# Linear attention in a four-layer kernel: both rounds unrolled and interleaved, the positive part of the softplus made on VectorE instead of ScalarE

## The diff under test

The loop of two rounds becomes straight code in which each buffer exists once for either round. TensorE does transposes and projections of round 0, those of round 1, then the head sums and the output projection of round 0, and those of round 1. The magnitude of q and k is still made by ScalarE; for the positive part VectorE reads the projection from PSUM, scales and biases it (`shift`), and one later instruction takes its maximum with 0 and adds the logarithm. The denominator of the second place is now summed by TensorE in one bank (q1 k0 + q1 k1) instead of being added by VectorE from a copy that ScalarE made. The bias of the output projection is added to the residual by VectorE ahead of time instead of by a second matmul each. Exactly four chunks are normalised instead of six.

```diff
@@ -1269,22 +1269,28 @@
 class Linear:
-    SEMS = LN_SEMS + (" act scale_raw scale_ready proj_done abs_done softplus_raw value_ready products_ready sums_done"
-                      " sum_copied heads_ready out_done out_used")
+    SEMS = ("dve scale_raw scale_ready var_ready rstd_ready normed_ready normed_T_done normed_T_ready proj_done abs_done exp_done"
+            " shifted log_done value_ready products_ready sums_done sums_used inverted heads_ready out_done bias_added out_used")
     def __init__(self, K, name):
         self.K, self.S = K, semaphores(K.sem, name, self.SEMS)
     @staticmethod
     def buffers(K):
-        def chunks(n):
...
-        K.a_sum, K.a_inv, K.a_den, K.a_num, K.a_num2, K.a_out = chunks(1), chunks(2), chunks(1), chunks(2), chunks(1), chunks(2)
+        def halves(n):
+            return K.scratch(2 * n * CHUNK).rearrange("p (j i n) -> p j i n", j=2, i=n)
+        K.a_xn, K.a_xT = halves(2), halves(2)
+        K.a_abs, K.a_feat = halves(4), halves(4)
+        K.a_value, K.a_prod, K.a_inv, K.a_num = halves(2), halves(3), halves(2), halves(2)
+        K.a_stats = K.scratch(CHUNKS * CT * 6).rearrange("p (c t s) -> p c t s", c=CHUNKS, t=CT)
+        K.a_moments = K.scratch(CHUNKS * CT * 2).rearrange("p (c t s) -> p c t s", c=CHUNKS, t=CT)
+        K.a_var, K.a_rstd = (K.scratch(CHUNKS * CT).rearrange("p (c t) -> p c t", c=CHUNKS) for _ in range(2))
         K.a_scale = K.scratch(1)
         K.a_bias = K.scratch(2)
         K.a_ebeta = K.scratch(1)
@@ -1293,133 +1299,222 @@
         pass
     def gpsimd(self, pool):
-        loop(pool, CHUNKS + 2, lambda k: ln_rstd(self.K, self.S, pool, k))
+        K, S, nc = self.K, self.S, self.K.nc
+        for n in range(CHUNKS):
+            pool.wait_ge(S.var_ready, n + 1)
+            nc.gpsimd.tensor_tensor(K.a_rstd[:, n], K.a_var[:, n], K.half[:, :], ALU.pow).then_inc(S.rstd_ready, 1)
     def tensor(self, pe):
         K, S, nc = self.K, self.S, self.K.nc
-        pe.sem_inc(S.normed_used, 2)
         pe.wait_ge(K.s_load["linear"], 16)
-        def body(j):
+        def transpose(j):
             for i in range(2):
                 pe.wait_ge(S.normed_ready, 2 * j + i + 1)
+                if j:
+                    pe.wait_ge(S.normed_T_ready, i + 1)
                 for t in range(CT):
-                    m = nc.tensor.transpose(K.bank[i][:, t * P:(t + 1) * P], K.a_normed[i][:, t * P:(t + 1) * P], K.w.ident)
...
-            pe.wait_ge(S.heads_ready, j + 1)
+                    m = nc.tensor.transpose(K.bank[i][:, t * P:(t + 1) * P], K.a_xn[:, j, i, t * P:(t + 1) * P], K.w.ident)
+                m.then_inc(S.normed_T_done, 1)
+        def project(j):
+            for n, (w, i) in enumerate(((K.w.a_q, 0), (K.w.a_k, 0), (K.w.a_q, 1), (K.w.a_k, 1), (K.w.a_v, 0), (K.w.a_v, 1))):
+                pe.wait_ge(S.normed_T_ready, 2 * j + i + 1)
+                if j and n < 4:
+                    pe.wait_ge(S.abs_done, n + 1)
+                    pe.wait_ge(S.shifted, n + 1)
+                elif j:
+                    pe.wait_ge(S.value_ready, n - 3)
+                nc.tensor.matmul(K.bank[2 + n], w, K.a_xT[:, j, i, :], start=True, stop=True).then_inc(S.proj_done, 1)
+        def sums(j):
+            pe.wait_ge(S.normed_T_ready, 4)
+            if j:
+                pe.wait_ge(S.inverted, 2)
+                pe.wait_ge(S.sums_used, 3)
+            for n, (bank, parts) in enumerate(((0, (0,)), (1, (1, 2)), (2, (1,)), (3, (2,)))):
+                pe.wait_ge(S.products_ready, 3 * j + (1, 3, 3, 3)[n])
+                if not j and n >= 2:
+                    pe.wait_ge(S.abs_done, 4 + n - 1)
+                    pe.wait_ge(S.shifted, 4 + n - 1)
+                for p in parts:
+                    m = nc.tensor.matmul(K.bank[bank], K.w.a_heads, K.a_prod[:, j, p, :], start=(p == parts[0]), stop=(p == parts[-1]))
+                m.then_inc(S.sums_done, 1)
+        def out(j):
             for i in range(2):
+                pe.wait_ge(S.heads_ready, 2 * j + i + 1)
+                if j:
+                    pe.wait_ge(S.out_used, i + 1)
+                else:
+                    pe.wait_ge(S.abs_done, 8)
+                    pe.wait_ge(S.shifted, 8)
                 for t in range(CT):
-                    out = K.bank[5 + i][:, t * P:(t + 1) * P]
...
-        loop(pe, 2, body)
+                    m = nc.tensor.matmul(K.bank[4 + i][:, t * P:(t + 1) * P], K.a_num[:, j, i, t * P:(t + 1) * P], K.w.a_o, start=True, stop=True)
+                m.then_inc(S.out_done, 1)
+        transpose(0)
+        project(0)
+        transpose(1)
+        project(1)
+        sums(0)
+        out(0)
+        sums(1)
+        out(1)
     def scalar(self, act):
         K, S, nc = self.K, self.S, self.K.nc
-        ch = Chain(act, S.act)
         act.wait_ge(K.s_load["linear"], 16)
         nc.scalar.activation(K.a_ebeta, K.w.a_beta, ACT.Exp, scale=-1.0).then_inc(S.scale_raw, 1)
-        act.wait_ge(S.scale_ready, 1)
-
-        def body(j):
+        def normed_T(j):
             for i in range(2):
-                act.wait_ge(S.normed_used, 2 * j + i + 3)
-                nc.scalar.activation(K.a_xT[:, i, :], K.bank[i], ACT.Copy).then_inc(S.normed_T_ready, 1)
+                act.wait_ge(S.normed_T_done, 2 * j + i + 1)
+                nc.scalar.activation(K.a_xT[:, j, i, :], K.bank[i], ACT.Copy).then_inc(S.normed_T_ready, 1)
+        def magnitudes(j):
             for n in range(4):
-
                 act.wait_ge(S.proj_done, 6 * j + n + 1)
-                bias = K.a_bias[:, n // 2:n // 2 + 1]
-                ch(nc.scalar.activation(K.a_abs[:, n, :], K.bank[2 + n], ACT.Abs, scale=K.a_scale, bias=bias))
-                nc.scalar.activation(K.a_relu[:, n, :], K.bank[2 + n], ACT.Relu, scale=K.a_scale, bias=bias)
-            ch.settle()
+                nc.scalar.activation(K.a_abs[:, j, n, :], K.bank[2 + n], ACT.Abs, scale=K.a_scale, bias=K.a_bias[:, n % 2:n % 2 + 1])\
+                    .then_inc(S.abs_done, 1)
+        def exponentials(j):
             for n in range(4):
-                ch(nc.scalar.activation(K.a_abs[:, n, :], K.a_abs[:, n, :], ACT.Exp, scale=-1.0))
-            ch.settle()
+                act.wait_ge(S.abs_done, 4 * j + n + 1)
+                nc.scalar.activation(K.a_abs[:, j, n, :], K.a_abs[:, j, n, :], ACT.Exp, scale=-1.0).then_inc(S.exp_done, 1)
+        def logs(j):
             for n in range(4):
-                nc.scalar.activation(K.a_log[:, n, :], K.a_abs[:, n, :], ACT.Ln, bias=1.0).then_inc(S.softplus_raw, 1)
+                act.wait_ge(S.exp_done, 4 * j + n + 1)
+                nc.scalar.activation(K.a_abs[:, j, n, :], K.a_abs[:, j, n, :], ACT.Ln, bias=1.0).then_inc(S.log_done, 1)
+        def values(j):
             for i in range(2):
                 act.wait_ge(S.proj_done, 6 * j + 5 + i)
-                nc.scalar.activation(K.a_value[:, i, :], K.bank[6 + i], ACT.Identity, bias=K.w.a_bv).then_inc(S.value_ready, 1)
...
-        loop(act, 2, body, ch, 8)
+                nc.scalar.activation(K.a_value[:, j, i, :], K.bank[6 + i], ACT.Identity, bias=K.w.a_bv).then_inc(S.value_ready, 1)
+        normed_T(0)
+        act.wait_ge(S.scale_ready, 1)
+        magnitudes(0)
+        values(0)
+        exponentials(0)
+        normed_T(1)
+        logs(0)
+        magnitudes(1)
+        values(1)
+        exponentials(1)
+        logs(1)
     def vector(self, dve):
         K, S, nc = self.K, self.S, self.K.nc
         ch = Chain(dve, S.dve)
+        tt = nc.vector.tensor_tensor
         mul = lambda out, a, b: nc.vector.tensor_tensor(out, a, b, ALU.mult)
-        dve.sem_inc(S.out_used, 1)
+        chunk = lambda n: n // 2 + 2 * (n % 2)
+        def stats(n):
+            for t in range(CT):
+                ch(nc.vector.bn_stats(K.a_stats[:, n, t, :], K.x_tile(chunk(n), t)))
+            ch.settle()
+            for t in range(CT):
+                ch(nc.vector.bn_aggr(K.a_moments[:, n, t, :], K.a_stats[:, n, t, :]))
+            ch.settle()
+            nc.vector.tensor_scalar(K.a_var[:, n], K.a_moments[:, n, :, 1], EPS, None, ALU.add).then_inc(S.var_ready, 1)
+        def normalise(n):
+            dve.wait_ge(S.rstd_ready, n + 1)
+            for t in range(CT):
+                m = nc.vector.tensor_scalar(K.a_xn[:, n // 2, n % 2, t * P:(t + 1) * P], K.x_tile(chunk(n), t), K.a_moments[:, n, t, 0:1],
+                                            K.a_rstd[:, n, t:t + 1], ALU.subtract, ALU.mult)
+            m.then_inc(S.normed_ready, 1)
+        def shift(j, n):
+            dve.wait_ge(S.abs_done, 4 * j + n + 1)
+            nc.vector.tensor_scalar(K.a_feat[:, j, n, :], K.bank[2 + n], K.a_scale, K.a_bias[:, n % 2:n % 2 + 1], ALU.mult, ALU.add)\
+                .then_inc(S.shifted, 1)
+        def softplus(j, n):
+            dve.wait_ge(S.log_done, 4 * j + n + 1)
+            dve.wait_ge(S.shifted, 4 * j + n + 1)
```

(90 more changed lines are left out.)

## The program it belongs to

```python
x = x + 0.5 * _L1_ffn_ref(_layernorm(x, axis=-1), ...)          # "routed1"
x = x + _L1_attn_ref(_layernorm(x, axis=-1), L1_attn_beta, ...) # "linear"
x = x + 0.5 * _L1_ffn_ref(_layernorm(x, axis=-1), ...)          # "routed2"

def _L1_attn_ref(x, beta, Wq, bq, Wk, bk, Wv, bv, Wo, bo):
    s, b, d = x.shape            # here 2, 1024, 128
    h, dh = (16, 8)
    def proj(W, bias):
        y = x @ W.T + bias
        return y.reshape(s, b, h, dh).transpose(1, 2, 0, 3)
    q = proj(Wq, bq)
    k = proj(Wk, bk)
    v = proj(Wv, bv)
    scale = math.sqrt(dh) * jnp.exp(beta)[None, :, None, None]
    q = jax.nn.softplus(q / scale)
    k = jax.nn.softplus(k / scale)
    kv = jnp.cumsum(k[..., :, None] * v[..., None, :], axis=2)
    kn = jnp.cumsum(k, axis=2)
    num = jnp.einsum('bhsk,bhskv->bhsv', q, kv)
    den = jnp.einsum('bhsk,bhsk->bhs', q, kn)
    out = num / den[..., None]
    out = out.transpose(2, 0, 1, 3).reshape(s, b, d)
    return out @ Wo.T + bo
```

## Where the time went without the edit

| | before |
|---|---|
| median of 3 runs | 2228.6 us |
| profiled execution | 2233.79 us |
| its span in the profile | 2232.0 us |
| mean granted clock of TensorE | 0.849 |
| PE busy | 1662.2 us (74%) |
| PE weight load busy | 1042.0 us (47%) |
| DVE busy | 1278.7 us (57%) |
| ACT busy | 918.1 us (41%) |
| POOL busy | 289.7 us (13%) |
| DMA | 59.76 MB, mean 27 GB/s |

### Its profile

One profiled execution on the slowest core, in us unless ns is written; L12 is line 12 of the kernel. 1 busy time (PEld: TensorE's weight loads), 2 busy tenths in 40 slices (PEclk: granted clock), 3 DMA queues, 4 the chain that ended last, 5 costly groups with the idle time before them and its releaser, 6 DMA issues. The chain is left out here.

```text
span 2232.0 us, 29962 instructions
## 1 busy us (share of the span) xinstructions
PE 1662.2 (74%) x9515; PEld 1042.0 (47%) x9515; DVE 1278.7 (57%) x2857; ACT 918.1 (41%) x2009; POOL 289.7 (13%) x332
## 2 busy tenths in 40 slices
PE   4884899995883884578844487784567598999967
PEld 3883688874881542244533355463334121222224
DVE  5334545555333555445577676686755686878813
ACT  1661344431661333223211155361122276878862
POOL 3332000003332000000000000000002021222120
PEclk9996999995896997579966798897777598999988
DMA  8320000000320000000000000000000312220000
GB/s 328 98 59 16 1 1 1 1 1 12 100 57 18 0 0 0 0 1 0 0 0 0 0 1 1 0 0 0 0 0 28 99 37 72 53 52 7 2 1 19
DMA packets 47110, 59.76 MB, mean 27 GB/s; under 512 B 4688, under 2 KB 41616, under 8 KB 44688
## 3 DMA queue, kind: packets, MB, share of 16 engines
q1 hardware_dynamic: 42896, 49.87, 7.6%
q0 software_dynamic: 4096, 8.40, 1.3%
HBM read 34.33 MB, written 17.63 MB: 23 GB/s over the span
## 5 line engine op out<-in xcount | busy, mean ns | idle before, releaser
L2545 DVE TENSOR_REDUCE scratch<-psum 128x1 f32<-128x1024 f32 x256 | 300.5, 1219 | 86.0 <-PE psum L2368 86.0
L2505 ACT ACTIVATE scratch<-psum 128x512 f32<-128x512 f32 x512 | 273.0, 599 | 68.1 <-PE psum L2396 67.2
L141 POOL TENSOR_TENSOR ln_rstd<-ln_var_eps,minus_half 128x4 f32<-128x4 f32 x48 | 50.1, 1044 | 1065.0 <-DVE ln_var_eps L132 968.8
L2396 PE MATMUL psum<-w_moe,scratch 75*128 75x512 bf16 x512 | 165.0, 395 | 12.9 <-DMA w_moe<-dense_max 9.1
L159 PE MATMUL psum<-w_const,normed 128*128 128x128 f32 x136 | 30.8, 368 | 191.0 <-DVE normed L1464 99.6
L2409 PE MATMUL psum<-scratch 128*32 128x512 f32 x1024 | 139.9, 619 | 0.7 <-ACT scratch L2505 0.7
L2396 PEld LDWEIGHTS psum<-w_moe,scratch 75*128 75x128 bf16 x512 | 39.9, 98 | 186.4 <-ACT scratch L2505 128.1
L420 ACT ACTIVATE scratch<-psum,w_moe 128x128 f32<-128x128 f32 x368 | 105.5, 369 | 41.9 <-PE psum L347 41.7
L159 PEld LDWEIGHTS psum<-w_const,normed 128*128 128x128 f32 x136 | 20.9, 186 | 203.7 <-DVE normed L1464 95.5
L169 ACT ACTIVATE normed_T<-psum 128x512 f32<-128x512 f32 x32 | 19.1, 596 | 229.6 <-PE psum L159 229.6
L2367 PE MATMUL psum<-scratch,w_moe 64*128 64x512 bf16 x256 | 91.9, 413 | 24.9 <-DVE scratch L2545 13.0
(11 more groups left out here) (347 smaller groups left out, 3603.9 us busy)
## 6 DMA issues: line engine op xcount, KB each, us to landing
moe_out<-scratch SPq DMA_DIRECT2D x8, 512.0 KB, 3.8
dense_parts<-scratch SPq DMA_DIRECT2D x8, 384.0 KB, 3.6
w_moe<-dense_parts SPq DMA_DIRECT2D x16, 192.0 KB
scratch<-dense_parts SPq DMA_DIRECT2D x16, 192.0 KB
moe_slots<-residual SPq DMA_DIRECT2D x2, 1472.0 KB, 15.2
w_window<-in_window SPq DMA_DIRECT2D x1, 2372.5 KB, 14.6
w_routed<-in_routed SPq DMA_DIRECT2D x1, 2248.0 KB, 18.9
w_moe<-in_moe SPq DMA_DIRECT2D x1, 2133.0 KB, 9.3
```

Of the source, the lines that this page charges most:

```text
L2396: nc.tensor.matmul(K.bank[4 + e % 3], K.e_key[rows, n, h, kt * P:(kt + 1) * P], K.e_query[rows, n, h, half * CHUNK:(half + 1) * CHUNK], st ...
L2505: nc.scalar.activation(K.e_prob[:, g % 2, h, :], K.bank[4 + (QUAD * g + h) % 3], ACT.Exp, scale=E_D ** -0.5)\
L2545: nc.vector.tensor_reduce(K.e_max[:, w % 2, column:column + 1], K.psum[:, 2 * (at % 2) * CHUNK:2 * (at % 2 + 1) * CHUNK], AXX, ALU.max, ne ...
```

## Timing with the edit

The kernel now needs 2.3% less time.

The changed kernel takes 2178.5 us, the median of 4 runs (2175.66 to 2183.79), against 2229.6 us before (4 runs, 2228.57 to 2230.88). The ratio is 0.9773, with a 95% interval of 0.9753 to 0.9794: 51 us, or 2.3%, faster. The forecast was 2188 us in a range of 2178 to 2201, so the direction was right and the gain of 40.6 us was too small by 10.

The account below looks back on a forecast made before the run. The prediction took the linear stage as a serial chain bounded by VectorE's work and waits: 50 + 17 = 67 us instead of 107.6, so 2228.6 - 40.6 = 2188 us, in a range from 2178 to 2201 us.

Parts of the forecast that it names:

- It was a serial chain with no full engine: Linear stage, 107.6 us: PE busy 53, VectorE 48, ScalarE 32 us; VectorE waits 27.3 us for logarithms, 23.7 for output projection.
- VectorE's work stays near 50 us: Linear stage: VectorE's 48 us, less 5 for normalisations and 1.4 for additions, plus 8.3 for shifts and bias additions.
- The eight evictions: VectorE in the linear stage: eight added shifts, which read projections from PSUM, at about 0.69 us each.
- VectorE still waits 17 us: Linear stage after the change: VectorE's remaining waits, 17 us in all, added to 50 us of work.
- The walk: Linear stage's new order with old durations: VectorE waits 2 us at start, 7 logarithms, 3 first projection, 2 sums, 3 last.
- The second round's projections were to hide only in part: Linear stage: round-two projections, 840 ns a pass, hide partly behind the first round's softplus; the rest is within the 17 us.
- The bias matmuls are half of each wait for the output projection: Linear stage: PE loses the bias matmuls, 12.7 us busy and in effect half of each output projection wait.
- VectorE in place of ScalarE for the positive part: Linear stage: ScalarE loses eight positive parts, VectorE gains eight shifts at about 0.69 us; no separate gain given.
- The clock as the rival: Rival set for a follow-up run: low TensorE clock on the linear stage's chain, some 20 us of stage; no chance given.
- The feared loss of clock behind the stage: Routed block and stages after: TensorE's clock granted later, losing 52 us, kernel 2240 us; chance of slower 0.03.

## Looking back

### Why the prediction was right in direction and range, and 10 us short in size

**The cause, measured.** The kernel is 51 us faster (ratio 0.9773, 0.9753 to 0.9794) because VectorE, the engine with the most work in the linear attention that cannot be shortened, stopped waiting: its idle time in the stage fell from 59.7 to 6.5 us at nearly the same busy time (47.9 and 50.3 us), and the stage from 107.6 to 56.7 us. No single part did it. Taken one after the other, the stage measured 107.6 us before; 88.9 us with the bias added by VectorE instead of a second matmul; 85.5 us with the next normalisation also moved ahead of the wait for the logarithms; 68.6 us for the changed kernel with its two rounds one after the other; and 56.7 us with the rounds overlapped. So 18.7 us are the bias matmul, 3.4 us the place of the normalisation, 16.9 us the finer handing over inside a round, and 11.9 us the overlap of the rounds.

Each length is from one trace; the medians of the same kernels lie 20.3, 22.3, 36.1 and 51.1 us below the kernel before, which bears out the steps within 3 us, but does not by itself tell the 3.4 us from nothing. The steps depend on their order.

The 16.9 us come from a bundle of edits of which none was run alone, and how they share it is read from traces and not tested; the traces show VectorE's waits for the head sums and the output projection at 5.3 + 3.9 us a round without those edits, and at 1.0 + 1.6 us in round 0 and about 0.1 + 1.6 us in round 1 with them, some 14 us less in both rounds together, as each head sum is used when it is there and half of the output projection runs under the second reciprocal. Another 4.1 us are at the start of the stage, where VectorE takes the statistics of both chunks before it normalises either, and so no longer waits 1.12 us for GpSimd's inverse root behind each; 1.8 us of it are given back between the end of round 0 and the second round's first logarithm (13.5 us instead of 11.7).

**It was a serial chain with no full engine: right.** PE was busy 53 us, VectorE 48 and ScalarE 32 us of the 107.6 us stage, and VectorE waited 51 us for logarithms and output projections. Those two waits are 4.6 us now. A third one stood at nothing in the forecast: VectorE waited for GpSimd's inverse root once for each of six chunks, 1.12 us each and 6.7 us in all, and in the changed kernel not at all.

**VectorE's work stays near 50 us: right.** It measured 50.3 us. The eight evictions, forecast at 0.69 us, have a mean of 0.81 us in the group's row, but a row of four of them spans 2.96 us, so their share of the stage is near 0.75 us each.

**VectorE still waits 17 us: wrong, it was 6.5 us, and this term is the 10 us that the gain was short.** The walk put 7 us on the first logarithms (1.5 measured), 3 us on either output projection's second half (1.56 each), 2 us on the second round's head sums (no wait in the trace) and 2 us on the start (1.0); gaps too small to be waits make up the other 0.9 us. The term that was mis-sized most is the wait for the first logarithms, 5.5 of the 10.5 us.

With 15.3 us of VectorE's work ahead of them, the walk has the first logarithm used about 24 us into the stage. It was used 18.1 us into it, and 22.5 us in the kernel before. Of the 4.4 us between these two, 3.7 are gained ahead of the projections, which start 6.4 us into the stage instead of 10.2, for the most part because VectorE no longer waits for GpSimd between the statistics and the normalisation of each chunk. Only 0.7 us are gained from there on (11.7 us instead of 12.3): ScalarE makes no positive parts, but now reads v out of PSUM and copies the next transposes ahead of the logarithms.

The second half of an output projection is eight passes in 2.07 us at a granted clock of 0.50, the same level as before, so it is the missing one-row matmuls that make this wait 1.56 us and not 3. The first of the second round's head sums ran at 0.50 too, two passes in 2.05 us, but it starts with the first product, while VectorE makes the others. The second round's projections were to hide only in part; they took 5.42 us instead of 7.60, and VectorE had no wait before its first read of them, so they hid wholly.

The clock has a smaller part in the miss. The twelve passes of round 0 took 5.92 us at 0.87 instead of 8.48 at 0.63, and those of round 1 took 2.2 us less at 1.00 than at 0.71; an estimate from these is that a forecast with the old durations is too long by 4.8 us at most. How the walk came to each of its waits is not on record, so the rest of the 10.5 us is known by where it lay and not by how it was mis-sized.

**The bias matmuls are half of each wait for the output projection: wrong, they were two thirds and more.** For the second matmuls, which add the bias in one row each, the forecast went by their count. With the bias added by VectorE in the kernel before, a round's output projection fell from 11.6 to 3.74 us, the stage lost 18.7 us and the kernel took 2208.2 us instead of 2228.6. This is the largest single part, and the count of matmuls does not explain it. With the same number of matmuls, but with the bias matmul made 128 rows high instead of one, the stage lost 14.9 us and the kernel took 2215.1 us. Two things show in that trace. A pair of passes comes every 0.43 us instead of 0.72 at the same clock of 0.50, and the next weight load starts 0.41 us before the recorded end of the matmuls ahead of it instead of 0.07 us; and the granted clock rises from 0.50 (1.2 GHz) to 1.00 (2.4 GHz) within the projection, where it stayed at 0.50 for all 11.58 us before. The Trainium skill, in "TensorE: Matmul & The Clock Gate", section "LDWEIGHTS (loading the stationary operand)", has the load's time depend on its columns and not on its height; the trace agrees for the load alone, 308 ns for one row and 310 ns for 128. The same page's "Step-by-step: what each phase is for" has TensorE pull a weight load ahead of running matmuls where row groups don't conflict or the background buffer is free; at a clock of 0.50 the rows show the load pulled well ahead between full-height tiles, by 0.41 us, and hardly, by 0.07 us, between a one-row and a full one. Which of its two conditions fails here is not shown. Both effects count: where TensorE came to the one-row projection with a granted clock of 0.98, two passes took 0.42 us, so an estimate for all 32 passes at that clock is 6.7 us, against 11.6 us at 0.50 and some 3.6 us for full-height passes at 1.00 (two every 0.22 us).

**VectorE in place of ScalarE for the positive part: the prediction priced no gain for this move by itself, and there was none.** With the positive part put back on ScalarE in the changed kernel, the time was 2178.8 us against 2178.5, and the stage 1.5 us longer.

**The clock as the rival.** With TensorE kept busy in the waits of the kernel before, the mean granted clock of the stage rose from 0.61 to 0.82 and the time stayed (ratio 0.9991, 0.998 to 1.0003). The extra work did not keep the clock up where the chain runs: the output projection began 3.6 us after the last added matmul at 0.98 and went on at 0.50, with TensorE busy throughout. So this does not rule out that a clock held high on the chain would have given a part of the gain. How much of the changed kernel's gain would be left at the old clock stays open; no run held everything else and changed only the clock on the chain. The feared loss of clock behind the stage did not come: 0.79 in the 290 us behind it, 0.78 before.

**The range.** Its lower end of 2178 us was given without working, and the median of 2178.5 us is inside it by 0.5 us, with two of four runs outside. That the range held is luck; the direction and most of the mechanism are not.

### What to carry to other kernels

A chain between engines is shortened by handing over the smallest piece that the next engine can use (one head sum, one half of the output), and by giving the engine with the most unavoidable work whatever is independent for its waits; overlapping whole rounds was only 12 of the 51 us here. Look for one-row matmuls that add a bias: between full tiles they cost more than their share, and the same bias as a full-height matmul, or as one addition in a wait of another engine, gave 15 to 19 us of 107.6. When an order is rewritten, put down for each wait when its data will be ready and when the engine will ask for it: here the first logarithms came 6 us earlier than forecast, more than the clock can explain. Price TensorE at either clock too, and let the range hold both ends.

### What the runs showed of the hardware that was not expected

- One-row matmuls (1x128 weights) alternating with full ones take 0.36 us a pass at a granted clock of 0.50, and 0.21 us at 0.98. With both of full height a pass takes 0.21 us at 0.50 and 0.11 us at 1.00. Without the bias passes a full one takes 0.23 us (3.74 us for 16, at 0.53).
- With one-row matmuls in every second place the granted clock stayed at 0.50 for 11.58 us of unbroken work. In another run it went from 0.98 to 0.50 within such a projection and stayed there for 8.60 us, TensorE busy for all of them; 3.6 us of idle time lay ahead of that projection, so what made it fall is not shown. With full-height ones it rose from 0.50 to 1.00 in a projection of the same number of matmuls. So a TensorE that was busy throughout in the records was not granted its full clock by that.
- Matmuls added to the waits lifted the mean clock of a stage from 0.61 to 0.82, and the kernel's time did not change (ratio 0.9991, 0.998 to 1.0003).
